# First layer of an attention and expert kernel: when the loads are asked for, and in which step each piece of a group's work stands

### What is the reference?

```python
xn = _layernorm(x)                                  # x: 1 x 1024 x 256
# attention a: q, k normalised per head, with gains and biases, then rope (halves rotated)
q, k, v = split(einsum('bsh,oh->bso', xn, w_qkv))
q = _layernorm(q, qn_g, qn_b); k = _layernorm(k, kn_g, kn_b)
q = q * cos + _rotate_half(q) * sin                 # k likewise
weights = softmax(where(causal, -inf, q @ k.T / sqrt(D)))
s = (weights @ v) @ w_o.T
# attention b: rmsnorm(xn) * ln_w, q, k, v without head norms, rope, causal softmax,
# then @ wo + residual; eight experts, of which two are taken, follow
g = _silu(attention_b_and_experts(xn))
x = x + s * g
# then a second layer: windowed attention and experts
```

### Which lines change?

- The sync engine waits until the second part of x and the query rows of x have landed before it asks for the second part of group 0's weights, the tables of attention b, and all that follows.
- Group 0 gets steps of its own (`AT_START`); for the other groups the first round's rope moves from step -6 to -8 and its turn and split one step ahead, and the second query half (round 3) is turned and split one step later. The first of the projections moves one step back.
- In steps 1 and 6 of each group VectorE masks the scores ahead of scaling, rope and the reciprocals.
- The values are split two steps later, and the gains are multiplied into the tables in other steps (a step earlier for the keys, one later for the queries).

```diff
-    PRODUCT = {0: -13, 1: -11, 2: -10, 3: -9, 4: -8, 5: -7}
-    COPY = {k: k - 11 for k in range(6)}
-    STAT = {0: -9, 1: -7, 2: -6, 3: -5}
-    NORM = {r: STAT[r] + 2 for r in range(4)}
-    ROPE = {r: STAT[r] + 3 for r in range(4)}
-    TURN = {r: STAT[r] + 4 for r in range(4)}
-    SPLIT = {r: STAT[r] + 5 for r in range(4)}
-    V_SPLIT, V_LOW, W_SPLIT = -4,-3, (-15, -13)
+    PRODUCT = {**{0: -12, 1: -11, 2: -10, 3: -9, 4: -8, 5: -7}, "is": "PRODUCT"}
+    COPY = {**{0: -11, 1: -10, 2: -9, 3: -8, 4: -7, 5: -6}, "is": "COPY"}
+    STAT = {**{0: -10, 1: -7, 2: -6, 3: -5}, "is": "STAT"}
+    NORM = {**{0: -8, 1: -5, 2: -4, 3: -3}, "is": "NORM"}
+    ROPE = {**{0: -8, 1: -4, 2: -3, 3: -2}, "is": "ROPE"}
+    TURN = {**{0: -6, 1: -3, 2: -2, 3: 0}, "is": "TURN"}
+    SPLIT = {**{0: -5, 1: -2, 2: -1, 3: 1}, "is": "SPLIT"}
+    AT_START = {"PRODUCT": (-12, -11, -10, -9, -8, -7), "COPY": (-11, -10, -9, -8, -7, -7), "STAT": (-9, -7, -6, -5), "NORM": (-7, -6, -5, -4), "ROPE": (-6, -4, -3, -2), "TURN": (-5, -4, -2, -2), "SPLIT": (-3, -1, 0, 1)}
+    V_SPLIT, V_LOW, W_SPLIT = -2, -1, (-15, -13)
     O_MUL, O_ADD = 11, 12
-    MASK_FIRST = ()
-    KEY_GAINS, QUERY_GAINS = (2, 7), 9
+    MASK_FIRST = (1, 6)
+    KEY_GAINS, QUERY_GAINS = (1, 6), 10
...
     def at(table, s):
-
-        return [(i, r) for i in range(NGR) for r, o in table.items() if TILES * i + o == s]
+        first = AT_START[table["is"]]
+        found = [(0, r) for r in range(len(first)) if first[r] == s]
+        return found + [(i, r) for i in range(1, NGR) for r, o in table.items() if r != "is" and TILES * i + o == s]
...
             for t, (o, n) in enumerate(SLOTS):
                 sp.dma_start(G["x"][0:n, t, :], a["xq"][o:o + n, :]).then_inc(x_in[1], 16)
+            sp.wait_ge(x_in[1], 16 * (1 + len(SLOTS)))
             weights(0, 1)
             tables_in(sp, "b", tb_in)
```

### What does the profiler show before the change?

How to read it: one execution, slowest core, us unless ns; L and a number is a source line. 1 busy time by engine, 2 the same in 40 slices (tenths; PEclk the granted TensorE clock), 3 DMA queues, 4 the chain that set the end, 5 groups by cost and what they waited for, 6 DMA issues and landing times. The chain is left out here.

```text
span 628.3 us, 9932 instructions; the slowest of 8 cores (621.1 to 628.3 us)
## 1 busy us (share of the span) xinstructions
PE 541.9 (86%) x3292; PEld 468.4 (75%) x3292; DVE 365.9 (58%) x1015; ACT 307.2 (49%) x771; POOL 246.7 (39%) x301
## 2 busy tenths in 40 slices
PE   1758999999989899897889749999999679789994
PEld 1756898888878787886778649999999634567772
DVE  4586776666666867767574427555555425245541
ACT  3555676664775756847553414443443201214451
POOL 1125577244584665764630102233233224213330
PEclk9998999999999999999899979999999969559998
DMA  6371000202002011010010148955654090000000
GB/s 201 91 177 50 2 2 2 84 1 84 2 2 83 2 41 45 1 34 2 2 34 1 34 128 291 299 181 184 198 174 155 3 271 16 2 1 1 0 2 14
DMA packets 21921, 45.44 MB, mean 72 GB/s; under 512 B 2423, under 2 KB 14079, under 8 KB 21871
## 3 DMA queue, kind: packets, MB, share of 16 engines
q1 hardware_dynamic: 21871, 44.81, 23.6%
HBM read 44.59 MB, written 0.22 MB: 71 GB/s over the span
## 5 line engine op out<-in xcount | busy, mean ns | idle before, releaser
L1633 PE MATMUL e_psU<-e_xt,e_w_raw 128*128 128x212 f32 x448 | 90.2, 346 | 1.7 <-DMA e_w_raw<-in_w_experts 1.7
L1633 PEld LDWEIGHTS e_psU<-e_xt,e_w_raw 128*128 128x128 f32 x448 | 78.8, 192 | 1.9 <-DMA e_w_raw<-in_w_experts 1.8
L878 ACT ACTIVATE l_pr<-l_pr,l_nm 120x964 f32<-120x964 f32 (+4 forms) x56 | 56.0, 1001 | 39.3 <-DVE l_nm L1033 39.3
L1802 POOL TENSOR_TENSOR e_gl<-e_gf,e_gh 128x212 fp32r<-128x212 f32 x56 | 35.8, 640 | 91.6 <-ACT e_gh L1691 91.6
L886 ACT ACTIVATE l_pth<-l_psP 128x480 fp32r<-128x480 f32 (+2 forms) x104 | 50.7, 535 | 39.3 <-PE l_psP L740 38.9
L1039 DVE TENSOR_TENSOR l_ptl<-l_psP,l_pth 128x480 fp32r<-128x480 f32 (+2 forms) x104 | 59.7, 613 | 9.8 <-ACT l_pth L886 9.3
L63 PE MATMUL l_psS<-l_kh,l_qh 128*120 128x512 f32 (+4 forms) x104 | 43.8, 421 | 22.0 <-DVE l_nm L1033 22.0
L63 PE MATMUL l_psO<-l_pth,l_vh 128*128 128x240 f32 (+1 forms) x192 | 57.0, 297 | 1.9 <-DVE l_ptl L1039 1.9
L1033 DVE CUSTOM_DVE_ANT_0 l_pr<-l_psS,g_mask 120x964 f32<-120x964 f32 (+3 forms) x48 | 55.1, 1148 | 4.7 <-PE l_psS L65 4.6
L63 PE MATMUL l_psJ<-l_wh,l_xh 128*128 128x256 f32 (+2 forms) x148 | 49.9, 337 | 7.9 <-ACT l_vraw L846 6.8
L64 PE MATMUL l_psO<-l_ptl,l_vh 128*128 128x240 f32 (+1 forms) x192 | 53.5, 279 | 0.0
(11 more groups left out here) (231 smaller groups left out, 1417.2 us busy)
## 6 DMA issues: line engine op xcount, KB each, us to landing
e_w_raw<-in_w_experts SPq DMA_DIRECT2D x28, 768.0 KB, 5.3
kvc_w_raw<-in_w_experts SPq DMA_DIRECT2D x4, 768.0 KB, 13.0
c_raw<-in_w_qkv_c SPq DMA_DIRECT2D x5, 512.0 KB, 7.0
l_wraw<-in_w_qkv_b SPq DMA_DIRECT2D x4, 512.0 KB, 6.6
l_woraw<-in_w_o_b SPq DMA_DIRECT2D x4, 512.0 KB, 5.4
l_wraw<-in_w_qkv_a SPq DMA_DIRECT2D x4, 512.0 KB, 5.9
l_woraw<-in_w_o_a SPq DMA_DIRECT2D x4, 512.0 KB, 3.4
l_pr<-in_x SPq DMA_DIRECT2D x2, 512.0 KB, 3.5
```

The lines of the kernel that those rows point to most:

```text
L878: act.activation(x, x, ACT.Exp, scale=-1.0, bias=nm[0:r, c:c + 1], accum_out=rs[0:r, s:s + 1]).then_inc(probs, 1)
L1633: mm = pe.matmul(psU[n % NU][:, j * NS:(j + 1) * NS], W.raw[:, i % W.ring, c:c + P], xt[:, k, :], start=k == 0, stop=k == KT - 1)
L1802: pool.tensor_tensor(gl[:, n % G4, :], gf[:, n % G4, :], gh[:, n % G4, :].bitcast(F32), ALU.subtract).then_inc(g_lo, 1)
```

### What were the times without the change?

| | |
|---|---|
| median of 3 timed runs | 629.62 us (629.58 to 632.77) |
| profiled execution, its own time | 630.13 us |
| its span, slowest core (core 6) | 628.3 us |
| spans of the eight cores | 621.1 to 628.3 us |
| TensorE matmul busy | 541.9 us (86%) |
| VectorE busy | 365.9 us (58%) |
| ScalarE busy | 307.2 us (49%) |
| GpSimd busy | 246.7 us (39%) |

### Did it help?

New time over old: 0.9769, so faster.

The changed kernel takes 616.26 us (615.58 to 616.93, 4 runs) against 630.29 us for the kernel before beside it (629.58 to 632.77, 4 runs): a ratio of 0.9769, 95% interval [0.9742, 0.9796], 14 us less. The profiled execution took 616.53 us, with a span of 614.8 us on core 3.

A forecast was written before the change was run, and what follows sets the result against it. TensorE was taken as the limit in the first layer's attentions, so its standing still counts. The terms 6 + 7 + 1 - 2 gave about 12 us saved, hence 617.5 us, between 611 and 625 us.

The forecast's parts named there:

- the start: Beginning of the kernel, before the steady part: 6 us saved, 3.5 us from earlier x and 2.5 us from group 0's steps.
- the running groups: Steady part of the first layer's attentions: 7 us from step 1, 1 us from roped-tile waits, less 2 us given back.
- Step 1 loses its wait, about 7 us: Step 1 of the groups: TensorE's wait near 1.38 us, with rope ahead of the mask, goes about five times.
- the wait in step 3: Step 3 of each group: TensorE's wait of 1.27 us for masked maxima was to stay.
- Moving the later query half's split into step 1 gives some back, say 2 us: Steady groups: the split's move into step 1, together with the rope's into step 6, costs say 2 us.
- Rope in step 6 costs little: Step 6 of the groups: the rope's move there shares a give-back of say 2 us with the split's move.
- x lands 3.5 us earlier with the other loads held back: Kernel start: second part of x lands at 9.5 to 10 us instead of 13.41, first projection 3.5 us earlier.
- still ahead of their use: Kernel start: the held-back weights land at about 13.5 us, before they are needed.
- Own steps for group 0, 2.5 us: Group 0: earlier turns and later splits shorten TensorE's waits of 1.81 and 1.85 us for value copies, saving 2.5 us.
- The strongest way to the other side: Step 1 split adds some 2 us wait in eight groups, first rope 5 us late: 635 us; chance of slower 0.05.

### Why was the prediction right, and where its steps were not?

The forecast was 617.5 us with a range of 611 to 625 us; the kernel takes 616.26 us. That the total came out so near is in good part luck: the start was priced about 6 us too high, the running groups about 9 us too low.

**The main cause.** The gain is made in the running groups, by two edits that need each other: the first round's rope (the rotation of the first half of a group's keys) moved from step 1 to step 6 with its turn a step earlier, and the mask put ahead of it. From the first group's first mask to the last group's it is 14.7 us (medians of the cores, 257.1 us instead of 271.8 us). The pair alone, added to the kernel before, takes 12.2 us out of this stretch and 13.5 us off the time (641.07 us beside 654.54 us). The mask ahead alone gives nothing (653.29 beside 653.92 us). The changed kernel with the mask order alone undone loses 13.4 of the 14.7 us, and with the first round alone put back 10.8 us. The moved round alone, on the kernel before, was not run.

**"Step 1 loses its wait, about 7 us": the wait went, but the price was too low and the reason only half of it.** The prediction took one visible wait of TensorE, 1.38 us, for what the step was worth, left the wait in step 3 as it was, and set the rope's move down as a cost. The wait in step 1 had a second one behind it: with only the mask put ahead, it became 1.51 us for GpSimd's addition in step 2. What the change takes away is the whole chain rope, addition, turn out of steps 1 and 2, so the rope's move is one of the two halves of the cause. In the group near 200 us that is 1.99 us from mask 0 to mask 1 and 1.84 us from mask 2 to mask 3, with 1.13 us given back between. The wait in step 3, forecast to stay at 1.27 us, fell to 0.44 us in one group and 0.35 us in the next. It goes with the moved round: in the group near 200 us it is 0.23 to 0.35 us in every kernel profiled that has the move there, and 1.27 us in those that have not. Why it falls was not traced. The period of that group fell from 41.33 to 37.86 us. Of this TensorE's waits show 2.8 us, and the rest stays open.

**"Moving the later query half's split into step 1 gives some back, say 2 us": the other way, as far as it was run.** With that move and the value split undone together the stretch is 2.1 us longer and the period 0.70 us. What the split's move alone does was not run. In the kernel before VectorE waited 3.23 us on ScalarE for that split ahead of a group's first mask; with the two moves undone it waited 1.23 us there. The masks 6 and 0 are 5.45 us apart with the old place and 4.14 us with the new one.

**"Rope in step 6 costs little": right, because of the order alone.** Its norm stands in the same step. Behind the mask the rope waited 0.58 us for it and TensorE not at all; ahead of the mask it waited 1.72 us and made TensorE wait 1.67 us.

**"x lands 3.5 us earlier with the other loads held back": wrong.** The prediction took 13.41 us for the price of sharing the DMA engines with the loads behind x. x came 0.76 us earlier (12.65 us). It could not have moved VectorE's work by 3.5 us in any case: when x came at 13.41 us VectorE had stood idle for only 2.44 us. The held-back 512 KB of weights, asked for only at 12.65 us with 1 MB of tables right behind them, came 3.79 us later (18.48 for 14.69 us). They were said to be "still ahead of their use". But ScalarE converts them ahead of the next tiles of x, and so does VectorE since group 0's first projection stands one step later, where before it had normalised two tiles first. So TensorE stood still to 21.64 us instead of 18.20 us. By the medians of the cores, TensorE went on with the turns of x at 19.3 to 20.1 us in the four kernels with the wait and at 17.7 to 17.9 us in the four without. Whether the held-back loads would have cost anything with VectorE's old order was not run. The loads behind x hardly took anything from it. The Trainium skill, in "DMA: Bandwidth & Descriptors", "Queues, rings and completion order", says that each DMA engine consumes a ring's descriptors in order, so that what was asked for first is begun first. The 0.76 us agree with that.

**"Own steps for group 0, 2.5 us": the waits went, and some of the time came.** TensorE's waits for value copies fell from 6.8 to 4.2 us, but the first score then waited 1.96 us for the split query half. From the turns of x to the first mask it is 29.7 to 31.7 us in the kernels with the own steps and 33.1 to 34.1 us in those without.

So the start, forecast as 6 us, gave nothing in the profiled pair (51.5 us instead of 51.0 us to the first mask; 49.3 to 51.0 us in three experiments with the same start), and the running groups, forecast as about 6 us, gave 14.7 us. The strongest way to the other side that was named, a new wait for the split in step 1 and a late first rope, did not come.

### What carries over to other kernels?

When a wait on an in-order engine is to be taken away, look at what its release feeds next: here the wait moved one step on, to another engine's queue, until the whole chain (norm, rope, addition, turn) was given a step with slack. A piece that waits for another engine belongs behind the work that the bottleneck waits for, in each engine's program order. Holding back a load that is soon needed, to speed up one asked for earlier, has to be checked in the trace first: see which was landing late, how long its user had been idle, and who stands in line behind what is held back.

### What did the runs show of the hardware?

- A load asked for ahead of others was hardly slowed by them: x was in use from 13.1 us with 1.7 MB asked for behind it and from 12.4 us with nothing (medians of the eight cores; 12.7 to 13.1 us in four kernels and 12.2 to 12.5 us in four).
- VectorE's 0.69 us operations grew while GpSimd split the values (before, core 6):

```profile
36.29 1.22 DVE L1016 TENSOR_TENSOR l_m<-l_m 128x512 f32<-128x512 f32 x1
37.65 1.00 DVE L1011 TENSOR_TENSOR l_m<-l_m,l_tqb 122x512 f32<-122x512 f32 x1
38.72 1.07 DVE L1013 TENSOR_TENSOR l_m<-l_m,l_tqb 122x512 f32<-122x512 f32 x1
39.82 1.10 DVE L1016 TENSOR_TENSOR l_m<-l_m 122x512 f32<-122x512 f32 x1
...
36.23 4.15 POOL L1167 TENSOR_TENSOR l_vl<-l_vraw,l_vh 128x256 fp32r<-128x256 f32 x4 [15.79 <-ACT l_vh L871]
```

After the change the same ropes take 0.69 us each; the value split runs at 48.96 us there, behind them. The Trainium skill, in "SBUF — State Buffer", "SBUF: two separate sides", says that a VectorE operation with two SBUF inputs and a GpSimd operation that reads SBUF share one port pair, which the first holds for its whole instruction while the other is held off. The slowing agrees, the whole holding off does not: the four pairs took about 4.7 us together, from 36.23 us to 40.92 us. A strict taking of turns, by our estimate, would take about 5.6 us: four times 0.69 us and the 2.81 us that the same four operations of GpSimd took at 203.44 us of the kernel with the first round put back. So here they overlapped in part.
